# Reordering the work inside a software-pipelined step of a two-layer graph kernel

## What was changed

It only moves calls within a step; no operation is added, removed or resized. On TensorE, in the even step: the second product of the silu goes ahead of slot 2's filters, the adjacency transposes ahead of slot 4's filters, and the wide first visit of the filter product behind them. In the odd step: into_hidden goes ahead of slot 4's filters, and the third visit from behind the expansions of slot 8 to the end of slot 6. On VectorE: statistics ahead of residual; a stage of the silu ahead of distances; in the odd step keys goes ahead of owners, and softplus ahead of the lists of slot 6. On ScalarE: the copy of slot 8 goes ahead of the neighbour copy in the even step, and the exponential of the softplus ahead of a hidden stage in the odd one.

```diff
--- before.py
+++ after.py
@@ -487,16 +487,16 @@
                     edge_rows(b, m)
                 scatter_pair(b, 0)
                 expands(b, 2)
-                filter_pair(b, 2)
                 if s_2.within(NB):
                     layer(s_2, 2)
+                filter_pair(b, 2)
                 scatter_pair(b, 2)
                 expands(b, 4)
+                if q.within(NB):
+                    adjacency(q)
+                filter_pair(b, 4)
                 if (b + -2).within(NB):
                     first_product(b, (b + -2).pair, 0)
-                filter_pair(b, 4)
-                if q.within(NB):
-                    adjacency(q)
                 scatter_pair(b, 4)
                 if q.within(NB):
                     ranks(q)
@@ -529,18 +529,18 @@
                 expands(b, 4)
                 if (b + -2).within(NB):
                     first_product(b, (b + -2).pair, 1)
-                filter_pair(b, 4)
                 if s_d.within(NB):
                     into_hidden(s_d)
+                filter_pair(b, 4)
                 scatter_pair(b, 4)
                 expands(b, 6)
                 filter_pair(b, 6)
                 if f.within(NB):
                     features(f)
+                if (b + -2).within(NB):
+                    first_product(b, (b + -2).pair, 2)
                 scatter_pair(b, 6)
                 expands(b, 8)
-                if (b + -2).within(NB):
-                    first_product(b, (b + -2).pair, 2)
                 filter_pair(b, 8)
                 if s_1.within(NB):
                     neighbours(s_1, 2)
@@ -750,10 +750,10 @@
             def even_step(b):
                 f, q, nxt, y = rf_pair(b), prep_pair(b), b + 1, b + -4
                 s_e, s_2 = b + -E_STEP, b + -Z2_STEP
+                if f.within(NB):
+                    statistics(f, 0)
                 if s_e.within(NB):
                     residual(s_e)
-                if f.within(NB):
-                    statistics(f, 0)
                 lists_and_messages(b, 0)
                 if s_e.within(NB):
                     statistics2(s_e, 0)
@@ -766,10 +766,10 @@
                 if y.within(NB):
                     sum_out(y)
                 lists_and_messages(b, 2)
+                if s_2.within(NB):
+                    silu(s_2.pair, 2, 1)
                 if nxt.within(NB):
                     distances(nxt)
-                if s_2.within(NB):
-                    silu(s_2.pair, 2, 1)
                 if q.within(NB):
                     adjacency_out(q.pair)
                 lists_and_messages(b, 4)
@@ -806,13 +806,13 @@
                 lists_and_messages(b, 4)
                 if s_1.within(NB):
                     silu(s_1.pair, 1, 2)
+                if q.within(NB):
+                    keys(q)
                 if nxt.within(NB):
                     owners(nxt)
-                lists_and_messages(b, 6)
                 if s_d.within(NB):
                     softplus(s_d.pair)
-                if q.within(NB):
-                    keys(q)
+                lists_and_messages(b, 6)
                 lists_and_messages(b, 8)
 
             def step(b):
@@ -961,9 +961,9 @@
                     silu(s_2.pair, 2, 1)
                 if f.within(NB):
                     hidden(f.pair, 0, 1)
+                chunk_copies(b, 9)
                 if s_e.within(NB):
                     neighbours_out(s_e, 1)
-                chunk_copies(b, 9)
                 if m.within(NB):
                     squares(m)
 
@@ -988,11 +988,11 @@
                     softplus_of_d(s_d.pair, 0)
                 if s_1.within(NB):
                     silu(s_1.pair, 1, 1)
+                if s_d.within(NB):
+                    softplus_of_d(s_d.pair, 1)
                 if f.within(NB):
                     hidden(f.pair, 1, 1)
                 chunk_copies(b, 7)
-                if s_d.within(NB):
-                    softplus_of_d(s_d.pair, 1)
                 if q.within(NB):
                     features_out(q)
                 if s_d.within(NB):
```

## The program it belongs to

```python
h = relu(layernorm(x))
# layer 0, e = A = adj is sparse: the kernel lists up to 1280 edges of a graph, of 16384 entries
g  = exp(coeff * (e[..., None] - offsets) ** 2)            # b i j 64
hh = ssp(einsum('bijg,fg->bijf', g, W1) + b1)              # ssp = softplus - ln 2
Wf = (einsum('bijf,gf->bijg', hh, W2) + b2) * A * A
y  = einsum('bjf,bijf->bif', h @ Wa.T, Wf)
x  = x + ssp(y @ Wd1.T + bd1) @ Wd2.T + bd2
# layer 1, twice: h = silu((adj @ h) @ W + b)
h = relu(layernorm(x))
for _ in range(2):
    h = silu(einsum('bij,bjd->bid', adj, h) @ W + b)
x = x + h
```

## Where the time went without the edit

| | |
|---|---|
| measured time, median of 3 runs | 790.24 us (788.13 to 791.89) |
| the profiled execution's own time | 792.01 us |
| its span in the profile | 790.2 us |
| mean granted clock of TensorE | 0.982 |
| TensorE busy | 750.4 us (95%) |
| VectorE busy | 646.1 us (82%) |
| ScalarE busy | 645.5 us (82%) |
| GpSimd busy | 351.8 us (45%) |
| chain that ended last | TensorE 89%, issue 5%, ScalarE 2%, VectorE 1%, GpSimd 1%, DMA 1% |

### Its profile

How to read it: one execution, slowest core, us unless ns; L and a number is a source line. 1 busy time by engine, 2 the same in 40 slices (tenths; PEclk the granted TensorE clock), 3 DMA queues, 4 the chain that set the end, 5 groups by cost and what they waited for, 6 DMA issues and landing times.

```text
span 790.2 us, 20472 instructions
## 1 busy us (share of the span) xinstructions
PE 750.4 (95%) x5510; PEld 656.1 (83%) x5510; DVE 646.1 (82%) x2865; ACT 645.5 (82%) x1281; POOL 351.8 (45%) x611
## 2 busy tenths in 40 slices
PE   3789999999999999999999999999999999999972
PEld 2668898888988898888898888988898888898861
DVE  3667888888888898888988888888898888988751
ACT  1477788988988889888888988988889889888853
POOL 5434454544455544445554544455544445531111
PEclk9999999999999999999999999999999999999985
DMA  3111111211122012211211121122022211110100
GB/s 110 32 55 55 55 49 38 63 62 54 47 62 62 30 57 62 63 38 62 62 48 40 62 62 53 48 62 62 29 59 62 60 42 55 49 46 28 55 8 14
DMA packets 46880, 40.65 MB, mean 51 GB/s; under 512 B 4784, under 2 KB 38192, under 8 KB 46768
## 3 DMA queue, kind: packets, MB, share of 16 engines
q1 hardware_dynamic: 46768, 39.35, 16.4%
HBM read 34.81 MB, written 4.52 MB: 50 GB/s over the span
## 4 chain that ended last, share of the span: by engine, by line
PE 89%; issue 5%; ACT 2%; DVE 1%; POOL 1%; DMA 1%; SPq 0%; POOLq 0%; ACTq 0%; DVEq 0%
PE psT L329 43%; PE psY L329 18%; PE psM L329 13%; PE psX L329 11%; PE psM L413 1%; PE psM L423 1%; PE psX L399 1%; ACT KG L896 1%; DMA cst<-in_packed 1%; DMA eb<-edge_values 0%; POOL xb L1107 0%; DVE Wsc L596 0%; POOL rs L1039 0%; DVE msg L604 0%; ACT dsq L913 0%
## 5 line engine op out<-in xcount | busy, mean ns | idle before, releaser
L329 PE MATMUL psT<-parts,Q 128*128 128x384 f32 (+1 forms) x1280 | 269.3, 334 | 5.8 <-DVE Wsc L596 3.8
L596 DVE SCALAR_TENSOR_TENSOR Wsc<-KG,cst,psT 128x128 f32<-128x128 f32 x640 | 195.8, 343 | 43.3 <-ACT KG L896 41.7
L896 ACT ACTIVATE KG<-psT 128x512 f32<-128x512 f32 x320 | 188.8, 590 | 39.1 <-PE psT L329 39.0
L329 PEld LDWEIGHTS psT<-wT,hid 128*128 128x128 f32 x1280 | 168.8, 190 | 59.8 <-issue 59.3
L329 PE MATMUL psT<-wT,hid 128*128 128x128 f32 x1280 | 204.2, 282 | 1.1 <-ACT hid L850 0.8
L329 PEld LDWEIGHTS psT<-parts,Q 128*128 128x128 f32 x1280 | 194.1, 193 | 10.2 <-DVE Wsc L596 3.7
L329 PE MATMUL psY<-Wsc,msg 128*128 128x128 f32 x1280 | 195.0, 275 | 0.0
L604 DVE SCALAR_TENSOR_TENSOR msg<-psT,eT,KG 128x128 f32<-128x128 f32 x640 | 193.6, 343 | 0.6 <-PE psT L329 0.2
L329 PEld LDWEIGHTS psY<-Wsc,msg 128*128 128x128 f32 x1280 | 168.4, 192 | 0.7
L1035 POOL TENSOR_SCALAR tt<-mv 128x2 f32<-128x2 f32 x32 | 7.5, 234 | 289.5 <-DVE mv L586 289.5
L845 ACT ACTIVATE ex<-psX,cst 128x768 f32<-128x768 f32 (+1 forms) x96 | 92.3, 962 | 13.6 <-PE psX L329 13.6
(11 more groups left out here) (92 smaller groups left out, 1154.6 us busy)
## 6 DMA issues: line engine op xcount, KB each, us to landing
eb<-edge_values SPq DMA_DIRECT2D x128, 160.0 KB, 3.0
xin<-in_x SPq DMA_DIRECT2D x32, 128.0 KB, 3.0
adjin<-in_adj SPq DMA_DIRECT2D x32, 128.0 KB, 3.0
xpost<-in_x SPq DMA_DIRECT2D x32, 128.0 KB, 2.8
out<-res SPq DMA_DIRECT2D x32, 128.0 KB, 2.8
edge_values<-erow SPq DMA_DIRECT2D x64, 5.0 KB
cst<-in_packed SPq DMA_DIRECT2D x1, 582.5 KB, 4.1
iota<-in_slots SPq DMA_DIRECT2D x1, 320.0 KB, 5.1
```

The lines of the kernel that those rows point to most:

```text
L329: return nc.tensor.matmul(o, a, b, start=start, stop=stop)
L596: v.scalar_tensor_tensor(Wsc[b.p4][:, t * P:(t + 1) * P], KG[b.p4][:, t, 0, :], tcol[:, t:t + 1], psT[:, bank(b, t), 1, :], ALU.is_equal, ...
L896: a(KG[b.p4][:, t - 1:t + 1, :, :], psT[:, k:k + 2, 0:3:2, :], ACT.Copy).then_inc(S["gc_d"], 1)
```

## Measured

New time over old: 0.9948, so faster.

The changed kernel takes 784.19 us (median of 6 runs, 783.77 to 788.56) against 789.15 us (median of 6 runs, 787.26 to 791.89) for the one before: ratio 0.9948, 95% interval 0.9923 to 0.9972. It is faster by half a per cent, by 5.0 us with a 95% interval of 2.2 to 6.1, where the forecast was 798 us. The profiled execution took 783.78 us, its span is 781.9 us against 790.2, and its mean granted clock 0.986 against 0.982.

The account below looks back on a forecast made before the run. The prediction took TensorE to set the steady-state time. A new softplus wait of +0.4 us less 0.1 us from the copy gave +0.3 us a pair, +9 us over some 30 pairs: 798 us, range 786 to 804.

Parts of the forecast that it names:

- TensorE as the bound: Steady state: TensorE busy all the time, 22.8 us a pair; VectorE and ScalarE work counts only where a matmul waits.
- The moved products gain and lose nothing: TensorE: a moved filter product's entry and exit cost about 0.1 us each in the old place and the new.
- The copy gives back 0.1 us: Odd step, expansion of slot 2: ScalarE's last copy, now ahead of the neighbour copy, removes a wait, 0.1 us a pair.
- The lists slip, and the next expansion with them, by 0.3 to 0.4 us: End of odd step: softplus ahead of slot 6's lists and messages delays the next step's first expansion by 0.3 to 0.4 us.
- The list of what the expansion waits for: Next step's first expansion: forecast to free its banks on exactly the lists and messages of slot 6, starting at 418.53 before.
- The start and the tail should hardly move: Start and tail of the pipeline: hardly any change in time expected from the moves.
- the way to the other side: Moved products lose exposed weight loads, 0.1 us each at two of three, dln early enough: 784 us; faster given 0.17.

## Looking back

### Why the prediction was wrong

**The main cause.** 798 us was forecast, from +0.3 us for every pair of graphs; measured were 784.19 us, and most pairs became 0.07 us shorter. (A pair's period runs from one wide first visit of the filter product to the next, and it was 22.80 us.) The change takes two small waits of TensorE out of every pair of graphs, 0.14 us ahead of the rank product (psM<-upper,maskN) in the even step and 0.11 us ahead of the expansion of slot 2 in the odd step. The wait that it adds at the end of the odd step, where softplus now delays the lists on VectorE, is 0.16 us and not the 0.3 to 0.4 that was forecast. The single moves show it. The copy on ScalarE alone brings the period from 22.80 to 22.69 us and the time to 0.9947 of before. TensorE's new order of the even step alone brings 22.70 us and 0.9925. The odd step's moves alone cost: 22.96 us and 1.0052. All of the change together has a period of 22.73 us in most pairs, and 22.75 in the mean.

This accounts for about half of the 5.0 us between the medians. From the fifth wide visit to the last, 27 pairs with a granted clock of 1.00 in both traces, the changed kernel took 610.92 us, and the unchanged one 612.85 and 612.87 in two traces: 1.93 us. Another 0.44 us is a shorter wait behind the last of them. These 2.4 us are the change's own; the interval of the measured gain is 2.2 to 6.1 us. What is left lies in the start and the tail, where the matmuls' rate differs between executions, and it is not shown to be the work of the change.

**The steady state was rightly named as a place where a wait counts, and TensorE as the bound.** In it TensorE is busy all the time before and after. A wait of 0.11 us taken out by the one moved copy took 0.11 us off the period, and the 0.16 us put in by the odd step's moves added 0.16.

**"The moved products gain and lose nothing": right for the products themselves.** From the expansion of slot 4 to its scatter in the even step TensorE took 2.81 us and takes 2.81; around the third visit 2.96 and 2.97. (With TensorE's even step alone in the new order the first of these stretches took 2.85 us, so that the new places are free with the whole change and cost 0.04 us without the rest of it.) The entry and the exit of the product with 64 rows cost about 0.1 us each wherever it stands. The Trainium skill, "TensorE: Matmul & The Clock Gate", section "Step-by-step: what each phase is for", says that a weight load is pulled ahead of matmuls in flight where its row groups do not conflict or where it goes to the background buffer. The trace agrees in so far as most loads are hidden, and the load behind a product of 64 rows starts only 0.07 us before the record of that product ends (0.55 us of idle time ahead of it, 0.19 ahead of the product's own); it does not show which of the page's two conditions failed.

**"The copy gives back 0.1 us": right.** The copy moved alone gives 0.11 us a pair.

**"The lists slip, and the next expansion with them, by 0.3 to 0.4 us": the mechanism was right, the size was not.** This is the first step that failed: softplus on VectorE, put ahead of the lists and messages of slot 6, delays the expansion that waits for them. dln, the logarithm on ScalarE that softplus needs, came when it was forecast, at 417.05 on the time scale of the pair read before the change (measured 434.07, less 17.02, by which the expansion of slot 4 in that step is later), and softplus ended at 417.50 as forecast. The lists and messages take 1.15 us, and 417.5 + 1.15 is 418.65, where the forecast had 418.7 to 418.8, and the sum went on with the upper end of the slip, 0.4. Besides, the lists begin before the softplus has ended by the record (434.44 against 434.52), so that with the messages they end at 418.56 on that scale. The expansion starts 0.15 us behind them, at 418.71, so 0.18 us after its old 418.53 and not 0.3 to 0.4; by its distance to the scatter ahead of it, 0.16 us. With softplus behind the lists again, and all else as in the change, the kernel took 0.9907 of before, the distance was 0.37 us and the period 22.60 us: 0.13 us a pair is what this one move costs.

**The list of what the expansion waits for was too short, though this did not make the miss.** With softplus alone moved the kernel took 804.73 us against 790.99, 0.50 us more a pair, and the releaser of the expansion was the keys behind the lists (VectorE writes there the operand parts that the expansion multiplies), not the messages. The full change moves the keys ahead too, and so does not pay for them.

**One gain was left out: this is the second step that failed, and it turns the sign.** The forecast took TensorE's new order as worth nothing. The wait ahead of the rank product, 0.14 us a pair, stands in the trace before (0.55 us from scatter to ranks where 0.44 is usual, and 0.12 from ranks to expansion where it is 0.08 after the change) and was not priced. The ranks write banks that VectorE must first have read for its copy of the transposed adjacency. With the transposes ahead of the filters that copy comes earlier: with TensorE's even step alone in the new order the time from scatter to expansion around the ranks fell from 0.67 to 0.53 us. Without this term, even the right size of the softplus wait gives 0.16 - 0.11 = +0.05 us a pair, a slower kernel. With it the sum is -0.14 - 0.11 + 0.16 = -0.09 us, of which most pairs show 0.07; the rest is spread over distances that grew by 0.01 to 0.02 us each, the stretches around the moved products among them.

**"The start and the tail should hardly move": wrong by the traces, in part by the change.** The last three pairs before the last wide visit are shorter by 0.9 us, and behind it one wait is shorter by 0.44. Before, the filters there waited 0.76 us for hid, which ScalarE's hidden stage writes,

```profile
745.18 0.68 PE L329 MATMUL psT<-wT,hid 128*128 128x128 f32 x4 [0.76 <-ACT hid L850]
```

and after, at the same place, 0.32 us for a message:

```profile
738.03 0.68 PE L329 MATMUL psT<-wT,hid 128*128 128x128 f32 x4 [0.32 <-DVE msg L604]
```

With TensorE's even step alone in the new order this place is as short as with the whole change (0.92 us from the scatter to the filters against 0.93, and 1.37 before).

The rest is the rate of TensorE's matmuls at the two ends. At the start, the unchanged kernel alone differs by 2.1 us between two traces, with a granted clock of 0.50 (1.2 GHz) from 38 to 41 us in one, after TensorE had stood idle from 36.0 to 37.6 us, and 1.00 in the other, after nearly the same idle time (35.5 to 37.0 us). The Trainium skill, "TensorE: Matmul & The Clock Gate", section "What's actually happening", says that the number of matmuls at the low clock at the start varies between runs of the same kernel. The traces agree: in the two traces of the unchanged kernel the same eight matmuls at 27 us took 2.52 and 2.19 us, and the first wide visit 2.08 and 1.13. At the end, two matmul groups took the higher rate after the change and the lower before (from 1.79 to 1.28 us between dependent groups), which is 1.0 us of the 1.4 us that the tail became shorter.

**784 us did stand in the forecast, as the way to the other side, and that it came out is luck.** Its conditions were that the moved products lose their exposed weight loads, 0.1 us at two of three, and that dln comes early enough. Neither held: the products cost what they did, and VectorE stood idle 0.40 us for dln.

**What stays open.** Compared at the same mean granted clock of 0.986, the unchanged kernel took 787.2 to 788.7 us (8 executions) and the changed one 783.8 to 784.5 (4 executions). But the mean does not tell the rate at the start: with softplus alone moved it was 0.986 and eight early matmuls took 2.48 us, and with the odd step's moves 0.985 and the same eight took 1.42. So these 3 to 4 us can hold up to 1.7 us of the early rate. The changed kernel's one trace has the higher early rate, neither of the two traces of the unchanged kernel has it, and the change with softplus put back, with the same order on TensorE, has not: too few to say that the order has a part in it.

### What to carry to other kernels

Where one engine is saturated, read the distances between the starts of its instructions in one steady period, not its busy share: waits of 0.1 us did not show as idle time, yet each is worth nearly half a per cent of the period here, and one moved call on ScalarE brought as much as the whole change. When an operation is put ahead of another on a helper engine, list every semaphore that the saturated engine's next instruction waits on, since the last of them sets the cost (0.50 us a pair with the keys behind, 0.16 with the keys ahead). Price what a reordering does to the waits of its new neighbours too, as the largest gain here was one that the forecast did not have. And try each move by itself: without softplus ahead of the lists the change gives 0.9% and not 0.5%.

### What the runs showed of the hardware

The same eight matmuls at about 24 us took 2.48 us in seven of the nine traces, and 1.42 us in two. The clock column has 1.00 in all of them at that time, so that there the durations tell the rate and the column does not; later, from 38 to 41 us in one trace of the unchanged kernel, the column has 0.50, and a matmul group takes 2.08 us that took 1.13 under 1.00. And a wait that a trace shows as 0.16 us between two starts, with no idle time recorded in that pair, moved the period by 0.13 to 0.16 us (with softplus put back, and with the odd step's moves alone): a busy share of 100% hid it.
